# Metaformer layer on one core: projection's norm chains regrouped, triangle operands refilled once packed, feed-forward loop written out with a new order at its end

## The edit

1. Norm chains take 9 steps for the reciprocal root instead of 11, two steps of a higher order instead of three, so a chain has 15 steps (16 with its last) instead of 17 (18, and a copy).
2. Projection's two chains are divided at another place: the early one covers protein_pair, l_pair and the first 8 inter_pair tiles, the late one the other 16 inter_pair tiles and the next block's x. The slot tables move with that. A copy of the x coefficients that nothing read is gone.
3. The third x product (ab3) is written with the other two by one operation into the same buffer, and GpSimd reads it there; the stores of protein_pair's and l_pair's results are issued in the next block's x pass.
4. In the triangle stage a set of operands is loaded again once its last pair is packed and turned, no longer once its channels are summed. The loads for the mix stage have the same condition.
5. Feed-forward is written out in full. Its chain steps stand in one piece per slot, behind the split of the next group, the last two blocks have two chains each, groups are scaled two per slot at times from slot 64 on (GpSimd takes half of the second one), and the ring of `u_d` has four buffers instead of two.

```diff
-LN_STEPS = 17
+RSQRT_STEPS = 9
+LN_STEPS = 5 + RSQRT_STEPS + 1
+def rsqrt_step(v, step, y, t, var):
+    if step == 0:
+        return v.tensor_scalar(y.bitcast(I32), var.bitcast(I32), -0.5, float(RSQRT_MAGIC), ALU.mult, ALU.add)
+    part = (step - 1) % 4
+    if part == 0:
+        return v.tensor_tensor(t, y, y, ALU.mult)
+    if part == 1:
+        return v.scalar_tensor_tensor(t, t, 0.375 ** 0.5, var, ALU.mult, ALU.mult)
+    if part == 2:
+        return v.scalar_tensor_tensor(t, t, -1.25 / 0.375 ** 0.5, t, ALU.add, ALU.mult)
+    return v.scalar_tensor_tensor(y, t, 1.875, y, ALU.add, ALU.mult)
 def ln_step(nc, dve, step, stepped, before, stats, work, channels, mulv, addv, rstd, shift, plus=0.0):
...
-share_out(FIRST_LP, AT_X, 8, 2, 0, range(TPB))
-share_out(STATS_A, AT_X, 4, 2, 0, range(LP_EARLY, TPB))
-share_out(COEFS_A, AT_X + 3, 4, PAIR_PL, 0, range(PAIR_STEPS))
-share_out(STATS_A, AT_X + 8, 4, 3, 0, range(16))
-share_out(STATS_A, AT_PP, 5, 3, 0, range(16, TPB))
-share_out(STATS_A, AT_PP + 2, 6, 0, 1, range(TPB))
-share_out(COEFS_A, AT_LP, 7, PAIR_IX, 0, range(PAIR_STEPS))
-share_out(STATS_A, AT_LP + 3, 5, 1, 1, range(TPB))
-share_out(STATS_A, AT_IP + 2, 4, 2, 1, range(LP_EARLY))
...
-def pair_step(nc, dve, step, stepped, before, stats, work, kinds, scales, coefs, ready):
+IP_SPLIT = CHUNKS[0][1]
...
+def chain_of(i, t):
+    if i == 0:
+        return LATE, IP_TAIL + t
+    if i == 3 and t >= IP_SPLIT:
+        return LATE, t - IP_SPLIT
+    return EARLY, TPB * (i - 1) + t
+FIRST_STATS = [[] for _ in range(NG_A)]
+share_out(FIRST_STATS, AT_X, 8, 2, 0, range(TPB))
+share_out(FIRST_STATS, AT_X + 3, 8, 3, 0, range(IP_SPLIT))
+share_out(STATS_A, AT_X, 5, 2, 0, range(LP_AHEAD, TPB))
+share_out(STATS_A, AT_X + 2, 4, 3, 0, range(IP_SPLIT))
+share_out(COEFS_A, AT_X + 4, 4, EARLY, 0, range(CHAIN_STEPS))
+share_out(STATS_A, AT_X + 8, 4, 3, 0, range(IP_SPLIT, TPB))
+share_out(STATS_A, AT_PP, 5, 0, 1, range(TPB))
+share_out(COEFS_A, AT_PP + 5, 4, LATE, 1, range(CHAIN_STEPS))
+share_out(STATS_A, AT_LP + 4, 5, 1, 1, range(TPB))
+share_out(STATS_A, AT_IP + 3, 5, 2, 1, range(LP_AHEAD))
...
+            def store_out(n, i):
+                if i < 3:
+                    sp.wait_ge(multiplied, NG_A * n + PASS_END[i])
+                    dst, groups = (d["s_ab"], d["s_pp"], d["s_lp"])[i], (2 * NCG, NCG, NCG)[i]
+                    sp.dma_start(dst[0:P, :, bass.ds(CC * BLOCK_A * n, CC * BLOCK_A)],
+                                 low_out[i][:, 0:groups, :]).then_inc(stored[i], 16)
+                    for h in range(2):
+                        sp.dma_start(dst[P:N, :, bass.ds(CC * BLOCK_A * n + CC * HALF_A * h, CC * HALF_A)],
+                                     high_out[i][64 * h:64 * h + 64, 0:groups, :]).then_inc(stored[i], 16)
...
                                 store_xT(n, k)
+                                if n > 0 and k < 2:
+                                    store_out(n - 1, k + 1)
...
                                 store_xT(n, k)
-                    if i < 3:
-                        sp.wait_ge(multiplied, NG_A * n + PASS_END[i])
-                        dst = (d["s_ab"], d["s_pp"], d["s_lp"])[i]
-                        sp.dma_start(dst[0:P, :, bass.ds(CC * BLOCK_A * n, CC * BLOCK_A)],
-                                     low_out[i][:]).then_inc(stored[i], 16)
-                        for h in range(2):
-                            sp.dma_start(dst[P:N, :, bass.ds(CC * BLOCK_A * n + CC * HALF_A * h, CC * HALF_A)],
...
+                            store_out(n, i)
+                    if i == 0:
+                        store_out(n, 0)
...
-            if g == 0:
-                wait(coefs_ready, coefs_of(n + count // NG_A, i))
+            if g == 0 or (i == 3 and t0 == IP_SPLIT):
+                chain = chain_of(i, t0)[0]
+                wait(coefs_ready[chain], n + count // NG_A + 1 + (chain == LATE and i == 3))
             for t in which(i, t0, size):
-                ins = engine_op(tiles_in[i][:, t, :], coef[i][:, 0, t:t + 1], coef[i][:, 1, t:t + 1])
...
                 pool.wait_ge(multiplied, NG_A * n + AT_IP + g + 1)
-                tiles = slice(4 * g, 4 * g + 4)
-                nc.gpsimd.tensor_tensor(s["tri"][:, TPB * n + 4 * g:TPB * n + 4 * g + 4, :],
-                                        ip_prod[:, g % 4, :].rearrange("p (t c) -> p t c", t=4),
-                                        ab3[:, tiles, :], ALU.mult).then_inc(q_made, 1)
+                buf, a, t = (low_out[0], LOW, 4 * g) if 4 * g < LOW else (high_out[0], HIGH, 4 * g - LOW)
+                ab3 = buf[:, 2 * NCG:3 * NCG, :].rearrange("p g (a c) -> p a g c", a=a)[:, t:t + 4]
+                by_group = lambda ap: ap.rearrange("p t (g c) -> p t g c", c=CC)
+                nc.gpsimd.tensor_tensor(by_group(s["tri"][:, TPB * n + 4 * g:TPB * n + 4 * g + 4, :]),
+                                        by_group(ip_prod[:, g % 4, :].rearrange("p (t c) -> p t c", t=4)),
+                                        ab3, ALU.mult).then_inc(q_made, 1)
...
                         z = psZ[:, G % 3, :, :]
-                        gate = gate.rearrange("p (t c) -> p t c", t=size)
-                        v.tensor_tensor(out, z[:, :, 0:2 * HID].rearrange("p t (g c) -> p t g c", c=CC),
-                                        gate[:, :, 0:2 * HID].rearrange("p t (g c) -> p t g c", c=CC), ALU.mult)
-                        v.tensor_tensor(ab3[:, t0:t0 + size, :], z[:, :, 2 * HID:3 * HID], gate[:, :, 2 * HID:3 * HID],
-                                        ALU.mult).then_inc(multiplied, 1)
+                        gate = gate[:, 0:size * 3 * HID].rearrange("p (t c) -> p t c", t=size)
+                        v.tensor_tensor(out, z[:, :, 0:3 * HID].rearrange("p t (g c) -> p t g c", c=CC),
+                                        gate.rearrange("p t (g c) -> p t g c", c=CC), ALU.mult).then_inc(multiplied, 1)
...
-                need(sp, summed, CC * (g - 1))
+                if g >= 2:
+                    for packed in (turned, packed_act, packed_pool, packed_dve):
+                        sp.wait_ge(packed, PAIR * (g - 1))
                 for name in OPERANDS:
                     for dst, src in operand_loads(sets[g % 2], d, name, g, 0, N):
                         sp.dma_start(dst, src).then_inc(loaded[g % 2], 16)
-            sp.wait_ge(summed, CC * (NCG - 1))
+            for packed in (turned, packed_act, packed_pool, packed_dve):
+                sp.wait_ge(packed, PAIR * (NCG - 1))
             for p in range(2):
                 for k, ch in enumerate(CHUNKS):
                     load_turned(sp, d, s, p, k)
...
-SCALE_LAG, FINISH_LAG = 9, 10
+SLOTS_D = GROUPS_D * NBLK
+CHAINS_D = [(GROUPS_D * n + lo, GROUPS_D * n + hi) for n in range(NBLK)
+            for lo, hi in (((0, 6),) if n < NBLK - 2 else ((0, 3), (3, 6)) if n < NBLK - 1 else ((0, 4), (4, 6)))]
+CHAIN_D = {G: c for c, (first, end) in enumerate(CHAINS_D) for G in range(first, end)}
+CHAIN_SPLIT = 7
+STEPS_D = {}
+for _c, (_first, _end) in enumerate(CHAINS_D):
+    for _step in range(LN_STEPS):
+        STEPS_D.setdefault(_end + 1 + (_step >= CHAIN_SPLIT and _end < SLOTS_D), []).append((_c, _step))
+CHAIN_SLOT = {c: S for S, steps in STEPS_D.items() for c, _ in steps}
+SCALE_LAG, CATCH_UP = 9, SLOTS_D - 8
+SCALED_IN = {}
+_G = 0
+for _slot in range(SCALE_LAG, SLOTS_D + GROUPS_D):
+    _room = 1 if _slot < CATCH_UP or (_slot < SLOTS_D and _slot % 2 == 1) else 2
+    while _room and _G < SLOTS_D and _slot > CHAIN_SLOT[CHAIN_D[_G]]:
+        SCALED_IN.setdefault(_slot, []).append(_G)
+        _G, _room = _G + 1, _room - 1
+LAST_D = max(SCALED_IN) + 1
+SECOND_D = {groups[1] for _slot, groups in SCALED_IN.items() if len(groups) > 1 and _slot < SLOTS_D}
+TAIL_D = {G for _slot, groups in SCALED_IN.items() if _slot >= SLOTS_D for G in groups}
+HALVED_D = SECOND_D | TAIL_D
+U_RING = 4
 def ffn_phase(nc, d, s):
...
+            def scale_late(G):
+                chain_done(dve, G)
+                need(dve, final, G - U_RING + 1)
+                scale_op(lambda out, x, r, b: v.tensor_scalar(out, x, r, b, ALU.mult, ALU.add), G, range(2, 4), u_made_dve)
...
+            split_low(0)
+            for S in range(LAST_D + 1):
+                ready = SCALED_IN.get(S - 1, [])
                 for i in range(4):
+                    if 2 <= S < SLOTS_D + 2:
+                        stats_of(S - 2, i)
                 for i in range(4):
+                    if S + 2 < SLOTS_D:
+                        norm(S + 2, i)
+                if S < SLOTS_D and ready:
+                    finish(ready[0])
+                if S + 1 < SLOTS_D:
+                    split_low(S + 1)
+                for G in SCALED_IN.get(S, []):
+                    if G in TAIL_D:
+                        scale_late(G)
+                for link in STEPS_D.get(S, []):
+                    coef_step(*link)
+                if S < SLOTS_D:
+                    for G in ready[1:]:
+                        finish(G)
```

(171 more changed lines are left out.)

236 lines of the change are left out of this document (84 added, 152 removed).

## What the kernel has to compute

```python
def layer(x):                                  # x: (1, 192, 192, 128) float32
    z = ln(x, eps=1e-6)                        # then, with N = 192, EC = 128, C = 64:
    zn, pp, lp, ip = (ln(v, 1e-5) * g + b for v in (z, protein_pair, l_pair, inter_pair))
    gate_proj = lambda x, Wg, bg, W, b: sigmoid(x @ Wg + bg) * (x @ W + b)
    ab1, ab2, ab3 = (gate_proj(zn, *w) * zm for w in (w1, w2, w3))
    pp, lp, ip = gate_proj(pp, *w2), gate_proj(lp, *w1), gate_proj(ip, *w1)
    g = sigmoid(zn @ Wend + bend)
    block = (einsum('bikc,bkjc->bijc', pp, ab1)        # the triangle products, per channel c
             + einsum('bikc,bjkc->bijc', ab2, lp) + ab3 * ip)
    x = x + g * (ln(block, lnc_g, lnc_b) @ Wsum + bsum) * zm
    t = x.reshape(1, N * N, 128)               # feed-forward: 8 experts, the same top 2 for all tokens
    xh = ln(t)                                 # router weights come from mean(xh) over the tokens
    y = sum_e w[e] * (gelu(xh @ W1[e] + b1[e]) @ W2[e] + b2[e])
    return t + ln(y + xh) * gamma + beta
```

## The kernel as it stood

| what | before |
|---|---|
| time, median of 3 (lowest to highest) | 1568.2 us (1565.51 to 1568.58) |
| profiled execution, its own time / span | 1569.81 us / 1568.1 us |
| mean granted TensorE clock | 0.955 of full speed |
| PE / DVE / ACT / POOL busy | 1383.9 / 1223.8 / 986.0 / 1007.0 us |
| projection, stretch 355 to 400 us | PE busy 41.90 of 45 us, DMA share 0.96, granted clock 0.96 |
| triangle, stretch 715 to 760 us | PE busy 33.84 of 45 us, DMA share 0.65, granted clock 0.85 |
| triangle, stretch 661 to 667 us | PE busy 6.00 of 6 us, DMA share 1.01, 419 GB/s |
| triangle, stretch 673 to 679 us | PE busy 4.16 of 6 us, DMA share 0.04, granted clock 0.53 |
| mix, stretch 850 to 900 us | PE busy 48.09 of 50 us, DMA share 1.01 |
| feed-forward, stretch 1150 to 1200 us | PE busy 48.32 of 50 us, DVE 40.62, DMA share 0.26 |
| last stretch, 1530 to 1568 us | PE busy 7.09 of 38 us, DVE 18.24, POOL 12.68 |
| ScalarE waits for the inter/x chain, 50 to 590 us | 26.1 us in 12 waits, longest 2.3 |

### Its profile

One profiled execution on the slowest core, in us unless ns is written; L12 is line 12 of the kernel. 1 busy time (PEld: TensorE's weight loads), 2 busy tenths in 40 slices (PEclk: granted clock), 3 DMA queues, 4 the chain that ended last, 5 costly groups with the idle time before them and its releaser, 6 DMA issues. The chain is left out here.

```text
span 1568.1 us, 33771 instructions
## 1 busy us (share of the span) xinstructions
PE 1383.9 (88%) x9869; PEld 1152.2 (73%) x9869; DVE 1223.8 (78%) x4389; ACT 986.0 (63%) x2295; POOL 1007.0 (64%) x1547
## 2 busy tenths in 40 slices
PE   5999999999999996878778999779999999999992
PEld 2877777877777775767556666569898888999882
DVE  6898888888888973645479999757888888888874
ACT  3877777778778783322236777434676666766762
POOL 3888888888889884433337888533555555555553
PEclk9999999999999998989889999979999999999996
DMA  9989899989899978767678999311222222222212
GB/s 211 240 218 240 224 238 243 230 224 232 225 244 226 241 193 236 219 175 244 173 195 262 297 299 297 117 51 41 68 77 73 67 80 80 68 79 80 69 41 80
DMA packets 358354, 270.34 MB, mean 172 GB/s; under 512 B 60710, under 2 KB 333054, under 8 KB 358206
## 3 DMA queue, kind: packets, MB, share of 16 engines
q1 hardware_dynamic: 356924, 268.16, 63.7%
q10 hardware_dynamic: 1010, 0.20, 0.1%
q0 software_dynamic: 272, 0.21, 0.1%
HBM read 174.16 MB, written 94.37 MB: 171 GB/s over the span
## 5 line engine op out<-in xcount | busy, mean ns | idle before, releaser
L1466 ACT ACTIVATE hT<-psH_d,b 128x512 f32<-128x512 f32 x288 | 197.8, 689 | 171.4 <-PE psH_d L1506 171.3
L1491 PE MATMUL psY_d<-w,hT 128*128 128x128 f32 x2304 | 268.9, 275 | 0.0
L1491 PEld LDWEIGHTS psY_d<-w,hT 128*128 128x128 f32 x2304 | 262.9, 192 | 0.1
L639 PE MATMUL psZ_a<-w_all,xT_a 128*128 128x128 f32 x1728 | 239.1, 283 | 23.4 <-ACT xT_a L549 23.4
L639 PEld LDWEIGHTS psZ_a<-w_all,xT_a 128*128 128x128 f32 x1728 | 216.6, 197 | 30.8 <-ACT xT_a L549 28.4
L639 PE MATMUL psZ_a<-w_all,xT_block 128*128 128x384 f32 x576 | 213.3, 493 | 9.2 <-DVE ab_a L710 9.2
L565 ACT ACTIVATE sig_a<-psZ_a 128x256 f32<-128x256 f32 (+1 forms) x360 | 153.8, 427 | 93.3 <-PE psZ_a L639 53.5
L1524 POOL TENSOR_TENSOR u_d<-u_d,gamma 128x512 f32<-128x512 f32 x72 | 95.9, 1331 | 159.9 <-ACT u_d L1452 142.3
L626 PE MATMUL psT_a<-ident,shared 128*128 128x128 f32 x1152 | 189.3, 278 | 4.7 <-issue 3.3
L626 PEld LDWEIGHTS psT_a<-ident,shared 128*128 128x128 f32 x1152 | 143.8, 144 | 55.9 <-issue 28.0
L577 POOL TENSOR_SCALAR shared<-shared,coefs_ix 128x128 f32<-128x128 f32 x348 | 154.9, 456 | 39.6 <-DVE coefs_ix L360 37.4
(11 more groups left out here) (219 smaller groups left out, 3023.7 us busy)
## 6 DMA issues: line engine op xcount, KB each, us to landing
shared<-in_x_dram SPq DMA_DIRECT2D x48, 512.0 KB, 5.6
scratch_xT<-xT_block SPq DMA_DIRECT2D x36, 512.0 KB, 4.9
shared<-scratch_xT SPq DMA_DIRECT2D x36, 512.0 KB, 4.8
scratch_x<-x_c SPq DMA_DIRECT2D x36, 512.0 KB, 4.0
shared<-scratch_x SPq DMA_DIRECT2D x36, 512.0 KB, 3.6
shared<-in_x_dram SPq DMA_DIRECT2D x48, 256.0 KB, 5.1
shared<-L_conv_protein_pair_dram SPq DMA_DIRECT2D x24, 512.0 KB, 7.3
shared<-in_L_conv_l_pair_dram SPq DMA_DIRECT2D x24, 512.0 KB, 6.2
```

The lines of the kernel that those rows point to most:

```text
L639: ins = nc.tensor.matmul(out, turned_x(G, i, t0, size)[:, j * P:j * P + P], rhs[i], start=True, stop=True)
L1466: nc.scalar.activation(hT[:, g % 2, f, :], psH[:, f, :], ACT.Gelu, bias=s["b1"][:, f:f + 1]).then_inc(gelued, 1)
L1491: ins = nc.tensor.matmul(psY[:, g % 2, i * CH:i * CH + CH], hT[:, g % 2, f, i * P:i * P + P], s["w2"][:, f, :], start=(f == 0), stop=(f == ...
```

## On the chip

The kernel now needs 5.7% less time.

| | before | after |
|---|---|---|
| time, median (lowest to highest) | 1566.86 us (1564.97 to 1568.58) | 1478.05 us (1476.01 to 1482.37) |
| ratio to before, 95% interval | | 0.9429 [0.9414, 0.9445] |
| profiled execution, its own time / span | 1569.81 / 1568.1 us | 1476.01 / 1474.3 us |
| mean granted TensorE clock | 0.955 | 0.974 |
| time at half clock, all of the span | 144.0 us | 79.0 us |

The account below looks back on a forecast made before the run. TensorE was taken to bound projection and feed-forward, operand loads the triangle stage, with short serial waits interrupting all three. Gains of 22 + 36 + 11 + 10 + 2 = 81 us gave 1487 us, range 1466 to 1514.

Parts of the forecast that it names:

- Triangle stage: Triangle stage: the next refill is issued during the present load; six groups gain nearly 6 us each, 36 us.
- Projection: Projection's inter passes: TensorE's 23.4 us of waits for turned copies go with eight inter tiles chained early; 22 us gained.
- Feed-forward chains: Feed-forward: ten chains lose nearly 20 us; placing their steps behind the split returns about 11 us.
- The end: After feed-forward's last product: six lagging groups remain instead of ten, taken two at a time; 10 us off 31.
- Shorter chains elsewhere: Outside the other terms' places: shorter norm chains give 2 us.
- The way to a slower result: Projection and triangle: load waits, unimproved triangle load rate and bunched chains' stalls give about 1590 us; slower 0.03.

## Afterwards

### Why the prediction was right

The forecast was 1487 us, a gain of 81 us, and the kernel took 1478.05 us, a gain of 89. The main cause is what was forecast: serial waits between engines that TensorE had to sit out went away, most of all the loads of the triangle stage that could not overlap. With the old refill condition put back alone (for the mix stage's first loads too), the kernel took 1517.88 us, 39.8 us more than with the whole change: 45% of the gain lies there.

- **Triangle stage, forecast 36 us, measured 42.6 between the traces and 39.8 by undoing it.** The forecast was that the sum which releases a refill stood behind transposes that waited for the load before. It was right: with the old condition and only the transposes at a group's end moved behind the last channel, the kernel took 1492.72 us, so the order of TensorE's instructions explains 25.2 of the 39.8 us. The other 14.7 us remain for the sums' ending later than the packing, and for what the later transposes cost. The 18 us forecast for a group were right (18.2 on average over six intervals). The term was a little too small because the one old interval that was read, 24.1 us, is at the low end: the six were 24.7 on average, which makes 39.0 us, and 1.2 us of the rest is the shorter norm chain at the start of the mix stage, which lies in this piece. Part of an old interval was slow work behind the stall: with the old condition, the granted clock was 0.55 in the 6 us in which a stall of 4.67 us ends. By the Trainium skill, TensorE: Matmul & The Clock Gate, What's actually happening, the throttled state is the default and activity releases it; the trace agrees, the clock is 1.00 in the next 6 us of full work.
- **Projection, forecast 22 us, measured 32.2.** The step on the wait was right in place and too small in size. The 23.4 us in which TensorE waited for turned copies were gone. Beyond them, six stretches of 3.4 us at half clock had stood in the old projection, and the blocks with one took 1.6 us more than those without, 9.5 us in all; the forecast left that out. In each block one group of the x pass also fell from 2.38 to 1.51 us while another rose from 1.58 to 2.07. Of the 32.2 us, 18.4 hang on dividing the inter tiles between the chains: with all of them in the late chain the kernel took 1496.45 us, and 1497.6 us with that chain at its old pace and place as well. What counts in the traces is the moment of the request against the moment at which the chain ends. Counted from a block's first l_pair product, the old chain ended at 6.7 us and was asked for at 4.5; the shorter chain ends at 5.4 to 5.9, and with the tiles divided it is asked for at 6.8. That last moment was seen in one execution of a kernel with the late chain placed two groups later, which ended at 7.1 to 7.3 us and was waited for up to 0.5; that kernel's times, 1476.7 to 1492.5 us, spread too far to test what the wait costs.
- **What the forecast missed in the projection:** the moved stores cost the last block a stall of 4.9 us on TensorE, since the store that frees the protein_pair buffer is issued only after that block's x pass, and 6.8 us of half clock come with it. From the first block's start to the last one's the projection gained 38.3 us; from there to the first triangle product it lost 6.2.
- **Feed-forward chains, forecast 11 us, measured 5.4.** This step failed. The old loss was put at nearly 20 us by reading one chain and taking it for all ten; measured slot by slot, ten slots exceeded 6.77 us by 13.5 us in sum. The return of 11 us came all the same (13.5 to 2.5), but that the size fits is luck: 11 of nearly 20 us had been forecast, and 11 of 13.5 were returned. What broke the sum is that the forecast let the slots with two groups scaled run for free: three of the last slots exceed 6.77 us by 5.8 us in sum, which took half of the 11 us back. No run put the old chains back, so the 11 us stand on the two traces alone.
- **The end, forecast 10 us, measured 8.7.** Six groups were left instead of ten, two at a time, as forecast. But without the doubled slots the kernel took 1480.32 us, the same within its spread: the end was 6.3 us longer and the products 5.6 us shorter. The shorter end and the stalls nearly cancel, so doubling the slots ahead of the last product brought nothing that can be measured. The sum of these two items, forecast 21 us, was 14.1.
- **Shorter chains elsewhere, forecast 2 us, measured 4.9** in mix and routing. TensorE's time at half clock in this piece fell from 28.8 to 20.5 us and its idle time from 31.0 to 29.0; no run isolated what of that is due to the chains.
- **The way to a slower result did not come about.** The forecast's rival was that measurements would wait for loads, that overlapping triangle loads would run at the old rate in sum, and that bunched chains would stall TensorE by 2 us more each. Although the DMA share had been 0.79 to 0.99 in the stretches of the old projection, VectorE's measurements waited only 11.8 us in all for protein_pair and l_pair loads, against 5.0 before, and not at all for inter_pair loads. The triangle loads ran faster in sum: the DMA engines moved 286 GB/s between the stage's first and last product (577.6 to 723.1 us), against 214 before (609.75 to 796.7), at a share of 0.97 against 0.72. A slot with a chain takes 0.3 us more than one without.

Measured less forecast was +10.2 (projection), +6.6 (triangle), +2.9 (mix) and -6.9 (feed-forward and end), in sum about 13 us against the 94 us between the two profiled executions. The errors were of opposite sign in part: that the total came within 8 us is partly luck.

### What to carry to other kernels

When a load's release hangs on a result, look at what stands in front of that result in its engine's queue: if it waits for the load before, the loads are serial although there are two sets of buffers. For a serial chain, compare the time at which it ends with the time at which its first user asks, and count both changes: here fewer steps moved the end forward by about 1 us, and giving the first users' data to an earlier chain moved the request back by 2.6 us. Work pulled out of a tail into loaded slots has to be priced in those slots. And before one interval or one slot is multiplied by their number, read the others.

### What the runs showed of the hardware that was not expected

A VectorE operation that starts inside a GpSimd TENSOR_TENSOR can last until that operation ends. In the timeline of the end of the kernel after, an operation on 8 elements per partition takes 1.12 us within a GpSimd operation; the same operation on 16 elements, with GpSimd idle, takes 0.18:

```profile
1445.21 0.18 DVE L120 SCALAR_TENSOR_TENSOR work_d<-work_d 128x16 f32<-128x16 f32 x1
...
1455.78 1.28 POOL L1526 TENSOR_TENSOR u_d<-u_d,gamma 128x512 f32<-128x512 f32 x1 [0.23 <-DVE u_d L1599]
1455.97 1.12 DVE L120 SCALAR_TENSOR_TENSOR work_d<-work_d 128x8 f32<-128x8 f32 x1
```

The feed-forward's norms (a TENSOR_SCALAR of 128x128, 288 in all) show it throughout: the 147 that started with GpSimd idle took 0.33 to 0.34 us each, and the 141 that started inside a GpSimd TENSOR_TENSOR took 0.40 to 1.44 us and ended 0.08 to 0.09 us behind it (one of them behind the next). GpSimd's TENSOR_SCALAR did not hold VectorE's small chain operations in this way: many of those that started inside one ended before it, in about 0.2 us.

Ahead of the longer stall near the end GpSimd has three such operations without a pause, and VectorE's four norms took 3.38 us, where in an undisturbed slot they take 2.46. They stand in front of the split (`xT_low`) that TensorE waits for:

```profile
1428.13 1.27 POOL L1533 TENSOR_TENSOR xh_b<-shared,b 128x512 f32<-128x512 f32 x1 [1.00 <-DVE ffn_sum L1593]
...
1428.81 3.38 DVE L1192 TENSOR_SCALAR shared<-shared,coef 128x128 f32<-128x128 f32 x4
1429.36 1.27 POOL L1537 TENSOR_TENSOR x_beta<-shared,beta 128x512 f32<-128x512 f32 x1
1430.59 1.26 POOL L1526 TENSOR_TENSOR u_d<-u_d,gamma 128x512 f32<-128x512 f32 x1
1432.11 0.68 DVE L1608 TENSOR_TENSOR out_buf<-u_d,x_beta 128x512 f32<-128x512 f32 x1
1432.72 0.68 DVE L1566 TENSOR_TENSOR xT_low<-psT_d,xT_high 128x512 fp32r<-128x512 f32 x1
```

The Trainium skill, GPSIMD Engine Reference, Specifications, says that GpSimd's interfaces to SBUF are shared with VectorE, with contention for VectorE instructions that have two SBUF inputs or run in a 2-port mode. The trace agrees, with 1.12 against 0.18 us for the operation on 8 elements. The 0.9 us by which the four norms lengthen are less than the 3.9 us by which that slot does; whether this contention or the longer wait for GpSimd's result makes the doubled slots long was not tried.
